# Edge-key loads on two queues, and the node stage's stores on SyncE, in a graph-network kernel

## The chip, the cores and the metric

One core of one Trainium2 chip. The metric is the device time of one execution in microseconds, lower is better. The engines are TensorE (PE in the profile), VectorE (DVE), ScalarE (ACT), GpSimd (POOL) and SyncE (SP). SP and ScalarE can issue plain DMAs, each on a queue of its own; GpSimd issues the indirect ones.

## The reference

50,000 nodes with 256 features, 25,000 edges sorted by destination, 20 attributes an edge. Two layers, each followed by a residual sum and a layer norm:

```python
row, col = src, dst
filt = silu(rbf @ Wf1 + bf1) @ Wf2 + bf2            # per edge, from its 20 attributes
agg  = segment_sum(x[col] * filt, row)              # layer 0 sums by SOURCE node
h    = silu(agg @ Wu1 + bu1) @ Wu2 + bu2
bn   = gamma * (h - mean(h)) * rsqrt(var(h) + eps) + beta
x    = layernorm(x + x + bn)
e    = relu((x[dst] - x[src]) @ theta.T + theta_b + x[src] @ phi.T + phi_b)
x    = layernorm(x + segment_max(e, dst))           # layer 1 takes the maximum by DESTINATION
```

Everything is float32.

## The kernel before

The kernel is written engine by engine: each engine has its own program, and counting semaphores order them. Inside a stage each engine runs a software pipeline (`pipeline`, L53): a list of (lag, body) pairs, where step c runs each body, in the order of the list, for tile c - lag. The order of that list is therefore the order of work on that engine. The stages follow each other:

1. Start. VectorE sets the padding of the key arrays (`s_pad`). SP then loads the keys, ten DMAs on its one queue: source and destination as sort keys (`key_i`), each again as the other end (`other_i`), and the destinations shifted by one (`next_dst`). Each is a main DMA of 127 rows of 196 words and a rest of 108 words. Behind them in SP's queue come the filter weights, 13 other weight and bias loads (`s_w_in`), the edge attributes (`attr_s`, L360, 127 rows of 196 x 20 words) and six small copies that assemble `wf1_s` (L368).
2. Counting (`sort`, first part), 49 tiles of 512 edges. VectorE builds one-hot rows of the source key, TensorE counts them (L592). VectorE waits for all ten key loads first (L995), though `split(0)` and `sort(0)` read only the source keys. GpSimd, after the weights, waits for all ten too (L455), lays out the payload words (L456 to L459), waits for the attributes and splits them into three bfloat16 parts a tile (`attr_parts`, L469 to L483).
3. Place stage (`place_edges`, from L608). TensorE waits for the weight copies, VectorE's first sums and the six `wf1_s` copies, then per tile computes the filter and looks up the edge's place; VectorE finds the place, GpSimd scatters the payload rows to `sorted0`.
4. Layer 0, 49 tiles of sorted edges; rows go to `d_sorted`, column sums to a small batch-norm step on VectorE (`bn`, 16 steps on `s_bn`), after which `shift` lets TensorE begin the node stage.
5. Node stage, 98 tiles of 512 nodes (four a partition; the last tile is shorter), six slots. SP loads x (L409) when the slot's two stores have landed; GpSimd gathers four times a tile from `d_sorted` (L541) when the same stores have landed; VectorE scales what was gathered (L1281); TensorE adds bias, 2x and the scaled rows into one of three pairs of PSUM banks (L770, L771, L775); VectorE takes the row statistics (L1292 to L1300); ScalarE takes roots (L924); VectorE inverts them (L1306, L1312); ScalarE writes both normed tables (L931, L933) and issues their two stores (L943), to `x1_tab` and `out`.
6. Layer 1, 49 tiles. SP loads edges, GpSimd gathers from `x1_tab` once all stores of the node stage have landed (L572), and scatters the last rows into `out`.

On VectorE, step c of the node stage scales tile c and then takes the statistics of tile c - 1; the inverse and the negative come ahead of both, for tile c - 2. On ScalarE the order is

```python
pipeline(act, NN + 1, SLOTS, [(1, node_stage(norm_rows)), (0, node_stage(roots)), (1, node_stage(store_nodes))])
```

Of the kernel before, what the change touches and what calls it, by code (L numbers as in the profile page):

```python
# [28 lines left out]
P = 128  # L29
# [56 lines left out]
def build(nc, x, src, dst, attr, wf1, bf1, wf2, bf2, wu1, bu1, wu2, bu2, gamma, beta,  # L86
          theta_w, theta_b, phi_w, phi_b, out):
    N, D = x.shape
    E, G = attr.shape
    KC = D // P  # L90
    NT = -(-E // TE)
    COLS = NT * SUB
# [11 lines left out]
    R = 4  # L104
    SLOTS = 6
    FAR = 3.0e38
    NN = N // (P * R)
# [7 lines left out]
    with ctx:  # L115
# [6 lines left out]
        def sem(name):  # L122
            return ctx.enter_context(nc.semaphore(name))
# [133 lines left out]
        s_const_v = sem("constants_cast")  # L257
        s_key_in = sem("keys_loaded")
# [38 lines left out]
        nd = {k: sem(f"node_{k}") for k in ("index", "cleared", "shift", "scaled", "z", "stats", "moments", "spread", "sd",  # L297
# [41 lines left out]
        def _(sp):  # L339
            sp.wait_ge(s_pad, 1)  # L340
            for tile, slot, arr in ((key_i, 0, src), (key_i, 1, dst), (other_i, 0, dst), (other_i, 1, src)):
                sp.dma_start(tile[0:FULL, slot, :],
                             arr[0:FULL * COLS].rearrange("(p t) -> p t", t=COLS)).then_inc(s_key_in, 16)
                sp.dma_start(tile[FULL:FULL + 1, slot, 0:REST],
                             arr[FULL * COLS:E].rearrange("(p t) -> p t", p=1)).then_inc(s_key_in, 16)
            sp.dma_start(next_dst[0:FULL, :],
                         dst[1:FULL * COLS + 1].rearrange("(p t) -> p t", t=COLS)).then_inc(s_key_in, 16)
            sp.dma_start(next_dst[FULL:FULL + 1, 0:REST - 1],
                         dst[FULL * COLS + 1:E].rearrange("(p t) -> p t", p=1)).then_inc(s_key_in, 16)
# [61 lines left out]
            pipeline(sp, NN + 1, SLOTS, [(0, node_stage(load_nodes))])  # L411
# [5 lines left out]
        def _(pool):  # L417
# [37 lines left out]
            pool.wait_ge(s_key_in, 16 * 10)  # L455
# [132 lines left out]
        def _(pe):  # L588
# [173 lines left out]
            pe.wait_ge(nd["shift"], 1)  # L762
# [72 lines left out]
        def _(act):  # L835
            act.wait_ge(s_w_in, 16 * 13)
# [101 lines left out]
            def store_nodes(t, rows=P, r=R):  # L938
                s = t.slot(SLOTS)
                act.wait_ge(nd["rows"], 2 * (t.n + 1))  # L940
                for table, norm in ((x1_tab, node_d), (out, node_x)):
                    to = node_tiles(table)[t.n] if rows == P else table[NN * P * R:N, :].rearrange("(p r) d -> p r d", r=R)
                    act.dma_start(to, norm[0:rows, s, 0:r, :]).then_inc(nd_out[s], 16)  # L943
# [453 lines left out]
```

## Time and profile before

| | us |
|---|---|
| median of 3 runs | 2356.32 (2354.67 to 2357.67) |
| the profiled execution: its time | 2355.09 |
| the profiled execution: its span | 2353.3 |
| TensorE busy | 1910.2 (81%) |
| VectorE busy | 1669.1 (71%) |
| GpSimd busy | 1477.2 (63%) |
| ScalarE busy | 1013.0 (43%) |

The span is what the trace covers; the execution's own time has a little more around it. Busy shares are averages over stages with different limits, so a stage is read from its own stretch. In a timeline row the first number is the start, the second the duration, then the engine (PE, DVE, ACT, POOL; SPq and ACTq are the queues of SP and ScalarE, whose rows are the issuing of a DMA and not its transfer), the line, the operation, what is written and read, and in brackets the engine's idle time before it and what ended it. Several like instructions in a row stand as one row with their count.

### The profile page before, as it was taken

To read this page: it belongs to the slowest core of one execution; us is meant where nothing else is said; L and a number is where in the kernel's file an instruction comes from. 1 tells how busy PE (TensorE), PEld (TensorE's weight loads), DVE (VectorE), ACT (ScalarE), POOL (GpSimd) and SP (SyncE) were. 2 spreads that over 40 slices of the span, in tenths; PEclk is the share of its full clock that TensorE was granted. 3 is DMA by queue.
4 is the path that set the end of the run, shared out by engine and by line. 5 is a ranking of instruction groups with operands and counts; after the bars stand their busy time and mean duration, and the time that the engine had idled before them with its cause. 6 is when DMAs were issued, how large, how long until landed. Compare 5 with 4: busy or idle time off the path is not lost.

```text
span 2353.3 us, 35305 instructions
## 1 busy us (share of the span) xinstructions
PE 1910.2 (81%) x8271; PEld 1203.0 (51%) x8271; DVE 1669.1 (71%) x5642; ACT 1013.0 (43%) x2163; POOL 1477.2 (63%) x1703
## 2 busy tenths in 40 slices
PE   3699999996999999777777777747877787787775
PEld 2488888874666666432333333315445544445542
DVE  5999999995999998777777777744444444444443
ACT  0033332222344444356767676654444444444442
POOL 2057777775444444376776767647777777777773
PEclk9999999997999999989999999978887888988887
DMA  2011111116666667269999999962333333333331
GB/s 51 31 54 63 68 67 62 63 71 180 174 181 188 178 178 227 78 219 310 311 317 320 312 316 315 307 201 81 79 85 90 93 96 97 97 98 98 99 99 48
DMA packets 242131, 353.21 MB, mean 150 GB/s; under 512 B 109307, under 2 KB 167475, under 8 KB 241962
## 3 DMA queue, kind: packets, MB, share of 16 engines
q0 software_dynamic: 65856, 141.45, 19.5%
q10 hardware_dynamic: 54004, 128.11, 14.8%
q1 hardware_dynamic: 122230, 83.20, 13.6%
q8 instruction: 15, 0.25, 0.0%
q14 instruction: 26, 0.21, 0.0%
HBM read 210.72 MB, written 180.54 MB: 166 GB/s over the span
## 4 chain that ended last, share of the span: by engine, by line
DVE 27%; issue 19%; DMA 18%; POOL 17%; PE 11%; ACT 3%; ACTq 1%; SPq 1%; DVEq 1%; POOLq 1%
POOL gathered_all L504 7%; DMA layer_all<-d_sorted,node_i 6%; DMA out_dram<-node_x_all 5%; DMA gathered_all<-in_x_dram,ends_i 4%; POOL out_dram L513 4%; POOL layer_all L541 3%; DVE msg_hot L1020 3%; POOL node_x_all L504 3%; DVE hot_lo L1025 3%; PE bank L812 3%; DVE picked L1105 3%; PE bank L814 3%; DVE pay_t L1120 2%; DVE layer_all L1206 2%; DMA node_x_all<-x_tab,ends_i 2%
## 5 line engine op out<-in xcount | busy, mean ns | idle before, releaser
L541 POOL DMA_INDIRECT layer_all<-d_sorted,node_i x392 | 391.2, 998 | 162.7 <-issue 112.8
L504 POOL DMA_INDIRECT gathered_all<-in_x_dram,ends_i x196 | 202.6, 1033 | 222.0 <-DVE ends_i L1142 170.0
L775 PE MATMUL bank<-layer_all,ident 128*128 128x512 f32 x392 | 213.1, 670 | 121.2 <-DVE layer_all L1281 121.2
L1366 DVE TENSOR_TENSOR_SCAN layer_all<-same_row,layer_all,bank 128x512 f32<-128x512 f32 x96 | 122.8, 1280 | 211.3 <-PE bank L814 211.3
L931 ACT ACTIVATE node_x_all<-bank,neg,inv 128x256 f32<-128x256 f32 x392 | 224.4, 573 | 94.5 <-DVE neg L1312 92.2
L496 POOL DMA_INDIRECT sorted<-pay_t,place_i x196 | 193.1, 985 | 88.8 <-issue 82.5
L513 POOL DMA_INDIRECT out_dram<-layer_all,tail_i x196 | 195.6, 998 | 78.9 <-issue 57.3
L504 POOL DMA_INDIRECT gathered_all<-x_tab,ends_i x196 | 188.5, 962 | 88.6 <-issue 59.4
L933 ACT ACTIVATE layer_all<-bank,neg,inv 128x256 f32<-128x256 f32 x392 | 225.7, 576 | 0.0
L504 POOL DMA_INDIRECT node_x_all<-x_tab,ends_i x196 | 185.2, 945 | 59.7 <-issue 58.2
L1281 DVE SCALAR_TENSOR_TENSOR layer_all<-layer_all,node_i,bank 128x256 f32<-128x256 f32 x392 | 161.9, 474 | 84.8 <-DMA layer_all<-d_sorted,node_i 84.5
L812 PE MATMUL bank<-h_xt,w_dst 128*128 128x512 f32 x392 | 216.0, 634 | 0.0
L771 PE MATMUL bank<-node_x_all,ident 128*128 128x512 f32 x392 | 206.8, 610 | 0.0
L814 PE MATMUL bank<-h_xt,w_src 128*128 128x512 f32 x392 | 201.3, 595 | 0.0
L775 PEld LDWEIGHTS bank<-layer_all,ident 128*128 128x128 f32 x392 | 72.5, 201 | 248.7 <-DVE layer_all L1281 187.7
L736 PE MATMUL bank<-wu_s,layer_all 128*128 128x256 f32 x784 | 181.4, 384 | 2.1 <-ACT layer_all L898 1.6
L647 PE MATMUL bank<-wf_s,h_xt 128*128 128x256 f32 x784 | 180.4, 383 | 2.1 <-issue 1.3
L725 PE MATMUL bank<-layer_all,wu_s 128*128 128x512 f32 x392 | 180.2, 603 | 0.0
L898 ACT ACTIVATE layer_all<-bank,cols 128x512 f32<-128x512 f32 x98 | 67.4, 687 | 241.3 <-PE bank L725 241.3
L736 PEld LDWEIGHTS bank<-wu_s,layer_all 128*128 128x128 f32 x784 | 145.0, 190 | 30.2 <-ACT layer_all L898 5.2
L979 ACT ACTIVATE layer_all<-layer_all,cols 128x512 f32<-128x512 f32 x98 | 70.7, 721 | 204.6 <-DVE layer_all L1366 204.6
L647 PEld LDWEIGHTS bank<-wf_s,h_xt 128*128 128x128 f32 x784 | 145.1, 190 | 21.4 <-issue 2.6
(186 smaller groups left out, 3961.9 us busy)
## 6 DMA issues: line engine op xcount, KB each, us to landing
node_x_all<-in_x_dram SPq DMA_DIRECT2D x97, 512.0 KB, 5.6
x_tab<-layer_all ACTq DMA_DIRECT2D x97, 512.0 KB, 3.6
out_dram<-node_x_all ACTq DMA_DIRECT2D x97, 512.0 KB, 5.2
edge<-sorted SPq DMA_DIRECT2D x49, 520.0 KB, 4.2
d_sorted<-layer_all ACTq DMA_DIRECT2D x49, 512.0 KB, 3.1
layer_all<-d_sorted,node_i POOLq DMA_INDIRECT x392
sorted<-pay_t,place_i POOLq DMA_INDIRECT x196, 2.5
gathered_all<-in_x_dram,ends_i POOLq DMA_INDIRECT x196
```

The lines of the kernel that those rows point to most:

```text
L496: pool.indirect_dma_start(out=table, out_offset=bass.IndirectOffsetOnAxis(ap=place_i[:, s, g:g + 1].bitcast(U32), axis=0), in_=pay_t[:, s, ...
L504: pool.indirect_dma_start(out=to[:, g, :], out_offset=None, in_=table, in_offset=bass.IndirectOffsetOnAxis(ap=idx[g], axis=0)).then_inc(do ...
L513: pool.indirect_dma_start(out=out, out_offset=bass.IndirectOffsetOnAxis(ap=tail_i[:, t.slot(4), g:g + 1].bitcast(U32), axis=0), in_=sq[:, ...
L541: pool.indirect_dma_start(out=node_d[0:rows, s, j, :], out_offset=None, in_=d_sorted, in_offset=bass.IndirectOffsetOnAxis(ap=node_i[0:rows ...
L647: mm = pe.matmul(filt_bank[j][:, (g % 2) * D:(g % 2 + 1) * D], h1[:, t.slot(2), c, g * P:(g + 1) * P], wf2_s[:, c, :], start=(c == 0), sto ...
L736: mm = pe.matmul(bank[2 + j][:, (g % 2) * D:(g % 2 + 1) * D], zt[:, s, c, g * P:(g + 1) * P], wu2_s[:, c, :], start=(c == 0), stop=(c == K ...
L771: pe.matmul(z[i], ident2[0:rows, 0:rows], node_x[0:rows, s, 2 * i:2 * i + 2, :].rearrange("p a d -> p (a d)"), start=False, stop=False)
L775: pe.matmul(z[i], ident[0:rows, 0:rows], node_d[0:rows, s, 2 * i:2 * i + 2, :].rearrange("p a d -> p (a d)"), start=False, stop=True).then ...
L812: pe.matmul(bank[5 + o][:, :], w_dst[:, c, o * P:(o + 1) * P], xt2[:, s, c, :], start=(c == 0), stop=False)
L814: mm = pe.matmul(bank[5 + o][:, :], w_src[:, c, o * P:(o + 1) * P], xt[:, s, c, :], start=False, stop=(c == KC - 1))
L931: act.activation(node_x[0:rows, s, j, :], z(j, rows), ACT.Identity, scale=inv[0:rows, s, 1, j:j + 1], bias=neg[0:rows, s, 1, j:j + 1])
L933: mm = act.activation(node_d[0:rows, s, j, :], z(j, rows), ACT.Identity, scale=inv[0:rows, s, 0, j:j + 1], bias=neg[0:rows, s, 0, j:j + 1])
```

## The change

The source-key pair stays on SP's queue with a semaphore of its own, `s_src_in`, and VectorE waits for that alone before it splits and counts; for the others it waits just before it compares neighbours (L1130), after the place stage. The other eight key DMAs are issued on ScalarE's queue, as the first thing ScalarE does. GpSimd waits for both. In the node stage SP issues the two stores of a tile, five steps behind the load of the same slot and ahead of the load in each step, and ScalarE issues none. The semaphore `shift` is dropped: TensorE waits for one more count of `s_bn` in its place, from the same VectorE instruction.

```diff
--- before.py
+++ after.py
@@ -104,6 +104,7 @@
     R = 4
     SLOTS = 6
     FAR = 3.0e38
+    BN_STEPS = 16
     NN = N // (P * R)
     TAIL = N - NN * P * R
     AHEAD = SLOTS - 1
@@ -255,6 +256,7 @@
         s_pad = sem("padding_set")
         s_const = sem("constants_made")
         s_const_v = sem("constants_cast")
+        s_src_in = sem("first_sort_keys_loaded")
         s_key_in = sem("keys_loaded")
         s_attr_in = sem("attributes_loaded")
         s_w_in = sem("weights_loaded")
@@ -294,7 +296,7 @@
         s_sum = sem("column_sums")
         s_bn = sem("batch_norm_step")
         s_bn_sd = sem("batch_norm_sd")
-        nd = {k: sem(f"node_{k}") for k in ("index", "cleared", "shift", "scaled", "z", "stats", "moments", "spread", "sd",
+        nd = {k: sem(f"node_{k}") for k in ("index", "cleared", "scaled", "z", "stats", "moments", "spread", "sd",
                                             "inv", "neg", "rows")}
         nd_in = [sem(f"node_in_{i}") for i in range(SLOTS)]
         nd_gathered = [sem(f"node_gathered_{i}") for i in range(SLOTS)]
@@ -338,15 +340,9 @@
         @block.sync
         def _(sp):
             sp.wait_ge(s_pad, 1)
-            for tile, slot, arr in ((key_i, 0, src), (key_i, 1, dst), (other_i, 0, dst), (other_i, 1, src)):
-                sp.dma_start(tile[0:FULL, slot, :],
-                             arr[0:FULL * COLS].rearrange("(p t) -> p t", t=COLS)).then_inc(s_key_in, 16)
-                sp.dma_start(tile[FULL:FULL + 1, slot, 0:REST],
-                             arr[FULL * COLS:E].rearrange("(p t) -> p t", p=1)).then_inc(s_key_in, 16)
-            sp.dma_start(next_dst[0:FULL, :],
-                         dst[1:FULL * COLS + 1].rearrange("(p t) -> p t", t=COLS)).then_inc(s_key_in, 16)
-            sp.dma_start(next_dst[FULL:FULL + 1, 0:REST - 1],
-                         dst[FULL * COLS + 1:E].rearrange("(p t) -> p t", p=1)).then_inc(s_key_in, 16)
+            sp.dma_start(key_i[0:FULL, 0, :], src[0:FULL * COLS].rearrange("(p t) -> p t", t=COLS)).then_inc(s_src_in, 16)
+            sp.dma_start(key_i[FULL:FULL + 1, 0, 0:REST],
+                         src[FULL * COLS:E].rearrange("(p t) -> p t", p=1)).then_inc(s_src_in, 16)
             sp.dma_start(wf1_left[0:G, 0, :], wf1).then_inc(s_filt_in, 16)
             for tile, w in ((wf2_s, wf2), (wu1_s, wu1), (wu2_s, wu2), (theta_n, theta_w), (phi_n, phi_w)):
                 sp.dma_start(tile[:, :, :], w.rearrange("(c p) d -> p c d", p=P)).then_inc(s_w_in, 16)
@@ -408,7 +404,14 @@
                 from_x = node_tiles(x)[t.n] if rows == P else x[NN * P * R:N, :].rearrange("(p r) d -> p r d", r=R)
                 sp.dma_start(node_x[0:rows, s, 0:r, :], from_x).then_inc(nd_in[s], 16)
 
-            pipeline(sp, NN + 1, SLOTS, [(0, node_stage(load_nodes))])
+            def store_nodes(t, rows=P, r=R):
+                s = t.slot(SLOTS)
+                sp.wait_ge(nd["rows"], 2 * (t.n + 1))
+                for table, norm in ((x1_tab, node_d), (out, node_x)):
+                    to = node_tiles(table)[t.n] if rows == P else table[NN * P * R:N, :].rearrange("(p r) d -> p r d", r=R)
+                    sp.dma_start(to, norm[0:rows, s, 0:r, :]).then_inc(nd_out[s], 16)
+
+            pipeline(sp, NN + 1, SLOTS, [(SLOTS - 1, node_stage(store_nodes)), (0, node_stage(load_nodes))])
             sp.wait_ge(s_placed1, 1)
             pipeline(sp, NT, 4, [(0, load_edges(1, l1))])
 
@@ -452,7 +455,8 @@
             pool.memset(attr_c[:, :, :, :], 0.0).then_inc(s_const, 1)
 
             pool.wait_ge(s_const, 13)
-            pool.wait_ge(s_key_in, 16 * 10)
+            pool.wait_ge(s_src_in, 32)
+            pool.wait_ge(s_key_in, 16 * 8)
             pool.tensor_copy(pay[:, 1, :, 1], other_i[:, 0, :])
             for a in range(2):
                 pool.tensor_copy(pay[:, a, :, 2], key_i[:, a, :])
@@ -759,7 +763,7 @@
                                    start=(g == 0), stop=(g == SUB - 1))
             mm.then_inc(s_sum, 1)
             pe.wait_ge(s_bn, 1)
-            pe.wait_ge(nd["shift"], 1)
+            pe.wait_ge(s_bn, BN_STEPS + 1)
 
             def node_rows(t, rows=P, r=R):
                 s = t.slot(SLOTS)
@@ -833,6 +837,16 @@
 
         @block.scalar
         def _(act):
+            act.wait_ge(s_pad, 1)
+            for tile, slot, arr in ((key_i, 1, dst), (other_i, 0, dst), (other_i, 1, src)):
+                act.dma_start(tile[0:FULL, slot, :],
+                             arr[0:FULL * COLS].rearrange("(p t) -> p t", t=COLS)).then_inc(s_key_in, 16)
+                act.dma_start(tile[FULL:FULL + 1, slot, 0:REST],
+                             arr[FULL * COLS:E].rearrange("(p t) -> p t", p=1)).then_inc(s_key_in, 16)
+            act.dma_start(next_dst[0:FULL, :],
+                         dst[1:FULL * COLS + 1].rearrange("(p t) -> p t", t=COLS)).then_inc(s_key_in, 16)
+            act.dma_start(next_dst[FULL:FULL + 1, 0:REST - 1],
+                         dst[FULL * COLS + 1:E].rearrange("(p t) -> p t", p=1)).then_inc(s_key_in, 16)
             act.wait_ge(s_w_in, 16 * 13)
             act.wait_ge(s_const, 8)
 
@@ -935,14 +949,7 @@
                     if j % 2:
                         mm.then_inc(nd["rows"], 1)
 
-            def store_nodes(t, rows=P, r=R):
-                s = t.slot(SLOTS)
-                act.wait_ge(nd["rows"], 2 * (t.n + 1))
-                for table, norm in ((x1_tab, node_d), (out, node_x)):
-                    to = node_tiles(table)[t.n] if rows == P else table[NN * P * R:N, :].rearrange("(p r) d -> p r d", r=R)
-                    act.dma_start(to, norm[0:rows, s, 0:r, :]).then_inc(nd_out[s], 16)
-
-            pipeline(act, NN + 1, SLOTS, [(1, node_stage(norm_rows)), (0, node_stage(roots)), (1, node_stage(store_nodes))])
+            pipeline(act, NN + 1, SLOTS, [(1, node_stage(norm_rows)), (0, node_stage(roots))])
             act.wait_ge(s_order, 3)
             with act.If(act.value_load(out_of_order_i[0:1, 0:1]) > 0):
                 sort(1, sort_s[1])
@@ -992,7 +999,7 @@
             dve.tensor_copy(iota_b[:, :], iota_f[:, :]).then_inc(s_const_v, 1)
             dve.tensor_copy(ident_b[:, :], ident[:, :]).then_inc(s_const_v, 1)
             dve.tensor_copy(before_b[:, :], before[:, :]).then_inc(s_const_v, 1)
-            dve.wait_ge(s_key_in, 16 * 10)
+            dve.wait_ge(s_src_in, 32)
             dve.wait_ge(s_const_v, 5)
 
             def split(a, so):
@@ -1127,6 +1134,7 @@
             split(0, sort_s[0])
             sort(0, sort_s[0])
 
+            dve.wait_ge(s_key_in, 16 * 8)
             dve.tensor_tensor(inversions[:, :], key_i[:, 1, :], next_dst[:, :], ALU.is_gt).then_inc(s_order, 1)
             dve.wait_ge(s_order, 1)
             dve.tensor_reduce(out_of_order[:, 0:1], inversions[:, :], mybir.AxisListType.X, ALU.add).then_inc(s_order, 1)
@@ -1249,7 +1257,8 @@
                                             in1=bn_tmp[:, :], op0=ALU.mult, op1=ALU.add))
             for j in range(2):
                 mm = dve.tensor_copy(shift_b[:, j, :], bn_tmp[:, :])
-            mm.then_inc(nd["shift"], 1)
+            assert steps[0] == BN_STEPS
+            mm.then_inc(s_bn, 1)
 
             def row_sums(of, t, s, rows=P, r=R):
```

## Rows read from the trace of the kernel before

**Rows 1.** Windows: stretch, length, busy us by engine, clock, DMA share, GB/s.

```profile
116.00:516.00 400.00, 394.11 (x2895) 339.09 (x2896) 393.75 (x1507) 123.22 (x244) 279.44 (x470) 1.00 0.18 63
...
1020.00:1570.00 550.00, 413.66 (x945) 164.04 (x943) 419.96 (x1818) 377.94 (x867) 372.58 (x374) 0.94 0.91 308
...
1060.00:1560.00 500.00, 382.75 (x874) 151.64 (x874) 389.89 (x1677) 346.29 (x796) 343.15 (x344) 0.95 0.92 311
```

**Rows 2.** Timeline of the first 60 us.

```profile
2.01 0.35 SPq L342 DMA_DIRECT2D key_i<-in_src_dram  x1
...
4.04 4.61 SPq L344 DMA_DIRECT2D key_i<-in_dst_dram  x1
...
27.69 0.27 DVE L1000 TENSOR_SCALAR part_i<-key_i 128x196 int32<-128x196 int32 x1 [24.05 <-DMA next_dst<-in_dst_dram]
...
29.98 0.29 SPq L360 DMA_DIRECT2D node_x_all<-in_edge_attr_dram  x1
...
35.59 0.69 ACT L840 ACTIVATE bn_mean<-before,cols 128x128 f32<-128x128 f32 x2 [31.38 <-DMA rows_b<-in_L_gnn_bf_dram]
...
38.01 0.53 POOL L456 CAST pay<-other_i 128x196 f32<-128x196 int32 x1
...
39.69 0.67 POOL L459 CAST pay<-other_i 128x196 f32<-128x196 int32 x1
```

**Rows 3.** Windows in which only keys, then only attributes, are loading.

```profile
9.00:22.00 13.00, 0.00 (x0) 0.00 (x0) 0.00 (x0) 0.00 (x0) 0.08 (x1) 1.00 0.07 21
50.00:60.00 10.00, 6.43 (x50) 4.50 (x48) 10.00 (x59) 0.00 (x0) 0.00 (x0) 1.00 0.06 27
```

**Rows 4.** Timeline, 68 to 132 us, from several engines.

```profile
68.21 9.25 SPq L368 DMA_DIRECT2D wf_s<-gathered_all  x6
...
110.37 0.51 POOL L469 COPY attr_left<-node_x_all 128x80 f32<-128x80 f32 x1 [70.01 <-DMA node_x_all<-in_edge_attr_dram]
...
113.07 0.25 POOL L475 CAST attr_c<-attr_left 128x80 bf16<-128x80 f32 x1
...
117.50 0.35 PE L608 MATMUL bank<-tot,before 128*128 128x2 f32 x2 [2.12 <-DVE shift L1049]
...
120.17 0.39 PE L629 MATMUL bank<-ident_b,attr_c 128*128 128x128 bf16 x4
...
123.29 3.72 PE L647 MATMUL bank<-wf_s,h_xt 128*128 128x256 f32 x16 [0.69 <-ACT h_xt L863]
...
130.35 1.28 DVE L1120 TENSOR_TENSOR pay_t<-bank,rows_b 128x512 f32<-128x512 f32 x2
```

**Rows 5.** Groups by line, 1060 to 1560 us: busy, mean ns | idle, releasers.

```profile
L541 POOL DMA_INDIRECT layer_all<-d_sorted,node_i x344 | 343.2, 998 | 144.7 <-issue 100.3 <-DMA out_dram<-node_x_all 43.5 <-DVE node_i L1216 0.9
...
L924 ACT ACTIVATE sd<-spread 128x8 f32<-128x8 f32 x88 | 19.4, 220 | 66.5 <-DVE spread L1300 66.5
```

**Rows 6.** Timeline of one loop of the node stage.

```profile
1200.15 0.34 ACTq L943 DMA_DIRECT2D x_tab<-layer_all  x1
...
1201.02 0.56 ACT L931 ACTIVATE node_x_all<-bank,neg,inv 128x256 f32<-128x256 f32 x1 [0.87 <-DVE neg L1312]
...
1204.63 0.24 ACT L924 ACTIVATE sd<-spread 128x8 f32<-128x8 f32 x1
...
1208.62 0.99 POOL L541 DMA_INDIRECT layer_all<-d_sorted,node_i  x1 [1.86 <-DMA out_dram<-node_x_all]
...
1218.64 1.65 DVE L1281 SCALAR_TENSOR_TENSOR layer_all<-layer_all,node_i,bank 128x256 f32<-128x256 f32 x4 [1.47 <-DMA layer_all<-d_sorted,node_i]
...
1222.90 0.34 ACTq L943 DMA_DIRECT2D x_tab<-layer_all  x1
```

**Rows 7.** Timelines at the stage's end; DMA issues with KB each, us to landing.

```profile
1544.30 0.39 SPq L397 DMA_DIRECT2D edge<-sorted  x1
...
1571.01 0.96 POOL L504 DMA_INDIRECT gathered_all<-x_tab,ends_i  x1 [24.63 <-DMA out_dram<-node_x_all]
...
next_key<-sorted SPq DMA_DIRECT2D x98, 2.0 KB, 4.0
```

## The prediction

> **What bounds the kernel now.** I read the long windows first, to see the limit of each stage; then the timeline of the first 130 us, with the idle time in brackets and what ended it; then the groups by line, the windows and the timeline of the node stage; last the end of that stage.
>
> The windows [rows 1] show two stages that this change can reach. In the place stage (116 to 516 us) VectorE is busy 393.75 of 400 us: it sets the pace, so whenever this stage starts earlier, everything behind it does. In the node stage (1020 to 1570 us) no compute engine is full; the DMA engines are busy 0.91 of the time at 308 GB/s.
>
> The start [rows 2]: VectorE's first use of the keys waits 24.05 us, until 27.69, for the last of five key loads, of which it needs only the first, issued at 2.01. SP cannot pass them faster: after the second load it stands 4.61 us in an issue. While keys alone load [rows 3] the DMA share is 0.07, one sixteenth, at 21 GB/s: one engine of 16 moves them. A load is 127 rows of 196 words, 99,568 bytes, so 4.7 us. The five come one after another, although a second one is issued while the first still moves; so they share one engine, and the first lands near 27.66 - 4 x 4.7 = 9 us.
>
> The reader should now look at the attribute load. It has 127 rows too (15,680 bytes each, 1.99 MB) and again shows one sixteenth (0.06), at 27 GB/s [rows 3]: 74 us. It is issued at 29.98 [rows 2] and GpSimd waits for it until 110.37 [rows 4]. Keys, weights and attributes thus fill one DMA engine from about 4 to 110 us without a pause. Behind the attributes in SP's queue stand the six small copies that assemble wf1_s, issued from 68.21 on [rows 4], and TensorE needs all six before L608. Today L608 runs at 117.50, after 2.12 us idle that VectorE ended; the attributes were there 7 us earlier.
>
> The node stage: the order of work on ScalarE is norm of tile t-1, roots of t, stores of t-1 (L945). So stores wait for a square root that they do not need: 66.5 us in 500, 88 tiles [rows 5]. Following one loop [rows 6]: store of t-1 issued at 1200.15; its slot's next gather starts on GpSimd at 1208.62; scale of t+5 at 1218.64, after its gather landed; VectorE then does the statistics of t+4, the roots of t+4 follow, and only then the store of t+3, at 1222.90. That is 22.75 us for four tiles, 5.69 a tile. The stretch of 500 us with these 88 tiles gives 5.68. This loop sets the rate. Two limits lie close below: GpSimd's four gathers at 998 ns and, by the gaps put down to issue (100.3 us over 344), 0.3 more each, 5.2 us a tile; and DMA, 5.68 x 0.92 = 5.2 us if it were always busy [rows 1].
>
> **Part one: keys.** Removed from SP: eight of its ten key issues, four loads of 4.7 us that all stand ahead of the weights and attributes; added to ScalarE: the same eight, ahead of its first work, which today starts at 35.59 [rows 2]. The new split of waits lets VectorE begin with the source keys. If ScalarE's queue uses the same DMA engine, its first 127 rows share it with the source rows, so these land between 9 and 9 + 4.7 = 13.7; I take 13.7, a start 14.0 earlier than 27.69. The counting stage moves with it, and L608 could run at 117.50 - 14.0 = 103.5.
>
> But that engine has the same work to do in whatever order: five key loads, the weights' share, the attributes. It still ends near 110.4, and wf1_s' six copies come behind: 120 rows of 512 bytes, 2.3 us at 27 GB/s if all are that engine's, almost nothing if they spread over many; I take 0.3, as SP could issue them all while the attributes still moved. L608 then runs at 110.7: 6.8 us gained, not 14.0. Is it the same engine? The rows show only that SP's loads of this shape always took the same one; the nearest row therefore says that the shape decides it, and I take that. The other end is that ScalarE's queue takes another engine: the source keys land at 9, the attributes 4 x 4.7 = 18.8 us earlier, and the gain is about 18.6.
>
> The Trainium skill ("DMA: Bandwidth & Descriptors", on why a DMA increments its semaphore by 16) says that 127 partitions put a DMA on one engine, and that both queues take the lowest-numbered one. By that rule the gain is 6.8, against 18.6 without it; the trace agrees on one engine, and does not show which.
>
> What could be late next: if the keys on ScalarE's queue land last, at 110.4, GpSimd's five casts (38.01 to 40.36 [rows 2], 2.35 us) come before the first attribute parts, which take from 110.37 to 113.32 [rows 4], 2.95. L629 would run at 115.7, still 4.5 before 120.17. VectorE uses the first filter output at 130.35, 3.3 us after TensorE is done with it near 127.0 [rows 4], so those 4.5 reach VectorE as up to 7.8. Gain of part one: 6.8; ends 4.5 and 18.6. ScalarE is free of its issues at the latest one load before the keys end, at 105.7; what hangs on it (z0, the weight copies) has then 5 us until 110.7. The later key wait on VectorE (before L1130, after 516 us) and TensorE's other semaphore cost nothing, the data being long there.
>
> **Part two: stores on SP.** Removed from ScalarE: two issues a tile, about 0.85 us between roots and norm (1200.15 to 1201.02 [rows 6]); VectorE's reciprocal covers most of it. Added to SP: those two, ahead of each load, with a wait for the norm rows of tile c-5. Behind that wait stands the load of c, which TensorE needs more than two tiles later. The store of t+3 no longer needs the roots of t+4. The shortest loop then runs from the store of t-1 to that of t+4: 22.75, plus 0.87 from roots to norm as today, plus 3.61 for eight norms (1201.02 to 1204.63 [rows 6]): 27.23 for five tiles, 5.45 a tile. At unchanged latencies 98 tiles gain 0.24 x 98 = 23 us. Transfers lengthen as DMA fills: 5.2 of 5.45 is 0.95 busy, and GpSimd stands at the same 0.95. If that eats everything, the gain is 0. Stores ahead of loads in one queue speak for the larger end; I take 15, about two thirds.
>
> At the end of the stage SP used to load the next layer's first edges early (1544.30), 27 us before the first gather at 1571.01, which waits for the last store. Now they come behind the last stores, and such a load takes 4.0 us [rows 7], like a store: I charge 1 us, 0 to 3.
>
> **Sum.** The profiled execution took 2355.09 (span 2353.3, 1.8 around it). 2355.1 - 6.8 - 15 + 1 = 2334.3. The median of the runs, 2356.32, lies 1.2 above it; I forecast 2335. Its own range, with part one 2 us either way and node gains of 8 to 20, is 2328 to 2345.
>
> **Rivals.**
> - DMA is full: the node stage keeps its rate. For it: 0.91 to 0.92 busy already. Against it: the loop explains 5.69 without it. Then 2356.3 - 6.8 + 1 = 2350.
> - ScalarE's queue has a DMA engine of its own for 127 rows. For it: nothing in the trace excludes it. Then 2356.3 - 18.6 - 15 + 1 = 2324; with the full 23, 2316.
> - Slower: SP becomes the queue that stalls. It waits for the landing of store c-6 to load c, and the store of c-4 stands behind that. It decides once a store takes longer than two tiles, 11.4 us, from issue to landing. At 12 us SP makes two tiles in 12 + 0.4, 6.2 a tile: 0.5 x 98 = 50 us more, 2356.3 - 6.8 + 50 = 2400. Against it: today a slot's next gather begins 8.5 us after the store's issue, and stores now go ahead of loads.
> - Nothing to see: two queues on one engine lose what the order wins (part one below 3), and DMA absorbs part two: 2353 to 2358.
>
> **Chances.** Forecast 0.5; DMA full 0.2; other engine 0.13; slower 0.07; nothing 0.1. A difference of 0.2% is 4.7 us, about what a measurement of this kernel can tell from no change. Faster: 0.5 + 0.13 + the 0.2 of a full DMA less 0.01 = 0.82; same 0.1, with 0.01 from there 0.11; slower 0.07. The range from 2316 to 2351 takes in the forecast, the full DMA and the other engine; it leaves out slower and nothing, 0.17.
>
> **What would show it.** Right: VectorE's L1000 near 14 us; attributes still landing near 110; L608 near 111, released by a DMA and not by VectorE; ScalarE's roots no longer followed by an issue; over 90 tiles in 500 us of node stage; DMA share near 0.95. Wrong: attributes landing at 92 (another engine); L608 still at 117; GpSimd's waits for stores longer than now, or SP's store issues late after the norm rows; TensorE waiting for node_x_all.

## The result and the profile after

The changed kernel takes 2314.31 us, median of 4 runs (2313.53 to 2315.25), beside 2355.68 for the kernel before on the same chip: 0.9824 of its time, interval 0.9807 to 0.9841. That is 41.4 us less, where 21 were forecast, and just below the low end of the range, 2316. The profiled execution took 2313.53, its span 2311.8.

Both parts gained, and together they make nearly the whole: the keys alone 5.4 us (e1), the stores alone 35.2 (e2). Stage by stage, by the first instructions of each in the two traces: the first node gather moves from 988.53 to 981.67 (6.9 earlier), the last from 1545.38 to 1501.53 (43.9, so 37.0 of it in the node stage), layer 1's first gather from 1571.01 to 1527.44 (43.6), the end from 2353.3 to 2311.8 (41.5). So 0.3 us went at the transition and 2.1 inside layer 1.

The start, as the timeline of the changed kernel has it (start, length, engine, line, and in brackets the idle time before and what ended it). Line numbers differ by 4 to 14 from those before: L1007 is the old L1000, L612 the old L608, L460 the old L456, L633 the old L629, L473 the old L469 and L1127 the old L1120 of [rows 2, 4]:

```profile
12.90 0.27 DVE L1007 TENSOR_SCALAR part_i<-key_i 128x196 int32<-128x196 int32 x1 [9.25 <-DMA key_i<-in_src_dram]
...
35.69 66.87 ACTq L848 DMA_DIRECT2D next_dst<-in_dst_dram  x1
...
102.65 1.28 ACT L854 ACT_TABLE_LOAD   x1 [102.65 <-issue]
...
104.69 2.08 PE L699 MATMUL bank<-wu_s,bn_mean 128*128 128x256 f32 x4 [7.04 <-ACT bn_mean L854]
...
106.80 0.42 DVE L1054 TENSOR_TENSOR bn_tmp<-bank,rows_b 128x256 f32<-128x256 f32 x1 [7.18 <-PE bank L699]
...
107.79 0.56 PE L612 MATMUL bank<-tot,before 128*128 128x2 f32 x2 [1.02 <-DVE shift L1056]
108.50 0.53 POOL L460 CAST pay<-other_i 128x196 f32<-128x196 int32 x1 [81.08 <-DMA next_dst<-in_dst_dram]
...
111.01 0.66 POOL L473 COPY attr_left<-node_x_all 128x80 f32<-128x80 f32 x1
...
114.47 0.61 PE L633 MATMUL bank<-ident_b,attr_c 128*128 128x128 bf16 x4 [1.83 <-POOL attr_c L479]
...
122.74 1.27 DVE L1127 TENSOR_TENSOR pay_t<-bank,rows_b 128x512 f32<-128x512 f32 x2
```

VectorE begins at 12.90 and not at 27.69. The reader should then look at the second row: ScalarE stands for 66.87 us in one issue, that of a last row of the keys. Until that issue is done, ScalarE cannot load its function table, and on the table hangs a chain to the place stage: ScalarE's z0, TensorE's product with wu_s, VectorE's sum and shift, TensorE's L612 at 107.79.

The node stage, first as one window (stretch, length, busy us by engine, clock, DMA share, GB/s), then GpSimd's and ScalarE's groups of the same stretch, which answer to [rows 5], then one tile as SP and ScalarE issue it, which answers to [rows 6]:

```profile
1060.00:1480.00 420.00, 335.29 (x787) 133.05 (x799) 354.98 (x1520) 317.78 (x722) 320.55 (x322) 0.98 0.97 340
```

```profile
L545 POOL DMA_INDIRECT layer_all<-d_sorted,node_i x322 | 321.3, 998 | 99.8 <-issue 88.4 <-DVE node_i L1224 6.1 <-DMA out_dram<-node_x_all 5.2
...
L938 ACT ACTIVATE sd<-spread 128x8 f32<-128x8 f32 x80 | 16.7, 209 | 55.1 <-DVE spread L1309 53.9 <-issue 1.1
```

```profile
1202.74 0.21 ACT L938 ACTIVATE sd<-spread 128x8 f32<-128x8 f32 x1 [0.16 <-DVE spread L1309]
1202.75 0.33 SPq L412 DMA_DIRECT2D x_tab<-layer_all  x1
...
1203.18 0.38 SPq L412 DMA_DIRECT2D out_dram<-node_x_all  x1
...
1203.55 0.56 ACT L945 ACTIVATE node_x_all<-bank,neg,inv 128x256 f32<-128x256 f32 x1 [0.60 <-DVE neg L1321]
...
1203.85 0.55 SPq L405 DMA_DIRECT2D node_x_all<-in_x_dram  x1
```

80 tiles in 420 us are 5.25 a tile. GpSimd needs four times 0.998 us and the 0.3 us of issue between, 5.2, and its waits for the stores have gone from 43.5 us in 500 [rows 5] to 5.2 in 420: it issues gathers almost without a gap, and so it sets the rate. The DMA engines are busy 0.97 of the time and move 340 GB/s where they moved 311 [rows 1]; always busy, they would allow 5.25 x 0.97 = 5.1 us a tile by this estimate, so that limit is close behind.

At the transition layer 1's first gather is now released by VectorE, which had waited for a next_key load behind the last stores, and not by the landing of out as in [rows 7]:

```profile
1520.69 0.39 SPq L412 DMA_DIRECT2D out_dram<-node_x_all  x1
...
1526.35 0.17 DVE L1150 SCALAR_TENSOR_TENSOR ends_i<-edge 128x8 int32<-128x8 f32 x1 [5.51 <-DMA next_key<-sorted]
...
1527.44 0.96 POOL L508 DMA_INDIRECT gathered_all<-x_tab,ends_i  x1 [24.91 <-DVE ends_i L1150]
```

### The profile page after: what moved, and what is told of

Same layout as the page of the kernel before. It is cut to its first block, busy times and chain, and to the rows that moved or that the text cites. A ratio compares the mean times of both kernels' runs of the same rounds, so it can differ in the third digit from the quotient of the medians.

```text
span 2311.8 us, 35203 instructions
## 1 busy us (share of the span) xinstructions
PE 1891.4 (82%) x8206; PEld 1195.7 (52%) x8271; DVE 1671.4 (72%) x5642; ACT 1015.0 (44%) x2163; POOL 1477.6 (64%) x1703
## 4 chain that ended last, share of the span: by engine, by line
PE 23%; POOL 21%; issue 18%; DMA 15%; DVE 12%; ACT 4%; another core or an unknown queue 4%; SPq 1%; POOLq 1%; DVEq 0%; ACTq 0%
POOL gathered_all L508 6%; DMA layer_all<-d_sorted,node_i 5%; PE bank L651 5%; DMA gathered_all<-in_x_dram,ends_i 4%; POOL layer_all L545 4%; POOL out_dram L517 4%; POOL node_x_all L508 3%; PE bank L816 3%; PE bank L818 3%; DVE layer_all L1214 3%; POOL sorted L500 2%; DMA out_dram<-node_x_all 2%; DMA node_x_all<-x_tab,ends_i 2%; PE bank L797 2%
## 5 line engine op out<-in xcount | busy, mean ns | idle before, releaser
L779 PE MATMUL bank<-layer_all,ident 128*128 128x512 f32 x392 | 201.3, 638 | 97.8 <-DVE layer_all L1290 97.7
```

The lines of the kernel that those rows point to most:

```text
L779: pe.matmul(z[i], ident[0:rows, 0:rows], node_d[0:rows, s, 2 * i:2 * i + 2, :].rearrange("p a d -> p (a d)"), start=False, stop=True).then ...
```

## The experiments

Times are medians, each beside runs of the kernel before on the same chip, and ratios are to those.

| kernel | us | ratio (95% interval) |
|---|---|---|
| e1 keys only | 2349.77 | 0.9976 (0.9966 to 0.9987) |
| e2 stores only | 2320.01 | 0.9852 (0.9837 to 0.9867) |
| e3 ScalarE's stores before roots | 2357.84 | 1.0015 (1.0005 to 1.0024) |
| e4 SP's stores after roots | 2322.17 | 0.9867 (0.9852 to 0.9883) |
| e5 e4, ScalarE kept busy | 2320.55 | 0.9859 (0.9843 to 0.9876) |
| e6 SP: load, then store | 2451.05 | 1.0406 (1.0389 to 1.0424) |
| e7 after, attribute load cut | 2302.64 | 0.9784 (0.9768 to 0.9801) |
| e8 after, all such loads cut | 2297.95 | 0.9760 (0.9743 to 0.9776) |
| e9 e4, ScalarE kept busy longer | 2321.38 | 0.9847 (0.9831 to 0.9863) |
| e10 loads held back | 2340.78 | 0.9925 (0.9909 to 0.9942) |
| e11 e8, edge loads early | 2300.61 | 0.9755 (0.9739 to 0.9772) |
| e12 loads after landing | 2358.01 | 1.0018 (1.0007 to 1.0029) |
| e13 loads and stores on ScalarE | 2351.64 | 0.9995 (0.9985 to 1.0004) |
| e14 stores on SP, loads on ScalarE | 2340.77 | 0.9949 (0.9928 to 0.9971) |

**e1 and e2: one part at a time.** e1 leaves the stores on ScalarE, e2 leaves all key loads on SP.

> Part one alone, the node stage's stores on ScalarE as before. If the two parts add up, this gives what the changed kernel's trace shows at the start: the first filter output is taken 7.6 us earlier, so about 2348. Rival: the start is worth nothing by itself because a later stage gives it back, 2355 to 2356. A DMA engine of its own for ScalarE's queue is already excluded by the trace (last keys at 108.5).

> Part two alone, key loads as before. If the parts add up: the node stage falls from 557 to 520 us between its first and last gather, less 3 us at the transition to layer 1, so about 2322. Rival: part of those 37 us needs the earlier start (for example by the clock), then 2330 or more.

Measured: 5.4 us less than before on its chip for e1, 35.2 for e2, 40.6 together, where the change has 41.4. The parts add. Part one is about as large as forecast (6.8), so nearly all of the miss is in the stores.

**e3 and e4: does the order against the roots matter?** This was the step on which part two rested. e3 keeps the stores on ScalarE and only turns the order round; e4 has them on SP, but released by ScalarE only behind the next roots.

```diff
 e3:
-            pipeline(act, ..., [(1, norm_rows), (0, roots), (1, store_nodes)])
+            pipeline(act, ..., [(1, norm_rows), (1, store_nodes), (0, roots)])
 e4, against e2:
-                sp.wait_ge(nd["rows"], 2 * (t.n + 1))
+                sp.wait_ge(nd["out"], 2 * (t.n + 1))      # raised by ScalarE behind its roots
```

> The kernel before, with ScalarE's three bodies in the order norm, stores, roots: the stores keep ScalarE's queue but no longer stand behind the next tile's roots. Theory order (the whole gain is that the stores no longer wait for the roots): 5.3 us a tile, about 2320. Theory queue (most of the gain is that stores run ahead of loads in one queue and so land sooner): landing stays near 7 us, the loop of five tiles is 27.2 us, 5.45 a tile, about 2333. Theory issue (what counts is ScalarE freed of 0.85 us a tile): no change, 2356, or slower, as the roots now stand behind two issues.

> Stores on SP ahead of the loads, but ScalarE releases them only after the next tile's roots, as before. Theory order: the loop of four tiles is back, about 2350 to 2356. Theory queue: stores land about 2 us sooner, the loop of four is 22.75 - 2 - 0.4 = 20.3, 5.1 a tile, so GpSimd's 5.2 sets the rate: about 2322, like stores on SP alone. Theory issue: also about 2322.

The order alone gains nothing (e3), and putting it back loses almost nothing (e4). e3 alone would not settle it, since it runs into a second limit. Its timeline on ScalarE:

```profile
1201.04 0.56 ACT L931 ACTIVATE node_x_all<-bank,neg,inv 128x256 f32<-128x256 f32 x1 [0.54 <-DVE neg L1312]
...
1204.20 0.60 ACT L933 ACTIVATE layer_all<-bank,neg,inv 128x256 f32<-128x256 f32 x1
1204.95 0.34 ACTq L943 DMA_DIRECT2D x_tab<-layer_all  x1
1205.38 0.39 ACTq L943 DMA_DIRECT2D out_dram<-node_x_all  x1
1205.89 0.21 ACT L924 ACTIVATE sd<-spread 128x8 f32<-128x8 f32 x1 [1.10 <-DVE spread L1300]
1206.64 0.56 ACT L931 ACTIVATE node_x_all<-bank,neg,inv 128x256 f32<-128x256 f32 x1 [0.54 <-DVE neg L1312]
```

Norms, two issues, roots, the wait for VectorE's inverse, and the next norm 5.60 us after the last one: with the issues ahead of the roots ScalarE's own chain is as slow as the old loop. So e4 is the test. In it the waits of GpSimd (engine, line, what it waited for, us in 420, times, longest) are as short as after the change:

```profile
POOL layer_all L548 <- DMA out_dram<-node_x_all: 6.4, 21, 0.3
```

**e5 and e9: is it ScalarE's time?** Both are e4 with activations into a scratch tile where the issues stood, two in e5 and three in e9, so that ScalarE has no more time than before. What they compute is not used.

```diff
+                for j in range(3):
+                    act.activation(h1[:, 0, j % 2, ...], h1[:, 1, j % 2, 0:D], ACT.Identity)
```

> The kernel of e4 (only the node stores are on the sync engine, and each is released after the next tile's roots, as before) with one thing added: two 256-column activations on ScalarE between the roots and the next norm, into a scratch tile, where the two store issues stood; they take the 0.87 us that the issues took. So it differs from the kernel before in the queue alone. Theory queue (a store lands sooner on the queue that also loads, and all of the gain is that): the time stays at e4's, 2318 to 2328. Theory ScalarE (the 0.87 us of issue lay in the loop, ahead of the norm, and all of the gain is that): the time goes back to 2345 to 2358. Both in part: the loop of four tiles in e4 is 22.1 us with 0.7 us of slack behind GpSimd; 0.42 us more ahead of the norm alone gives 5.45 to 5.5 us a tile and some 2335 to 2345.

> The kernel of e5 with three activations in the place of two, since the two took only part of the 0.87 us (a norm began some 0.8 us after its roots began there, against 1.1 to 1.2 us in the kernel before). With three it is some 1.3 us, no less than before. Theory queue: 2318 to 2328, as e4 and e5. Theory ScalarE: a norm that begins 0.42 us later or more puts the loop back to 5.5 us a tile and above: 2335 to 2358.

In e5 the two activations hide behind the wait for VectorE's inverse. In e9 they don't: a norm begins 0.92 us after the roots end, as against 0.58 in e4 and 0.99 before (means over tiles 15 to 81, from the starts and ends in the trace). The group of the three (ScalarE, same 420 us) has 240 of them, 82.3 us:

```profile
L951 ACT ACTIVATE h_xt<-h_xt 128x256 f32<-128x256 f32 x240 | 82.3, 405 | 0.5
```

The time doesn't change. e9 has the order of the kernel before and hardly more of ScalarE free than it (from a norm's end to the issue of its first store are 0.68 us there, 0.92 before); what is left of the change is that the stores come from SP's queue, with SP's loads behind them, and the gain is there.

**e6: the order in SP's queue.**

```diff
-            pipeline(sp, ..., [(SLOTS - 1, store_nodes), (0, load_nodes)])
+            pipeline(sp, ..., [(0, load_nodes), (SLOTS - 1, store_nodes)])
```

> The kernel of e2 (only the node stores on the sync engine) with the order of the sync engine's two steps turned round: first the load of tile n, which waits until the stores of tile n - 6 have landed, then the stores of tile n - 5. Nothing changes on ScalarE. Theory queue, in its form that order within the queue counts: a store is issued behind a load that waits for the store before it, some 0.5 to 1 us later than in e2, and lands behind that load's bytes: 2328 to 2345, with GpSimd waiting on the landing of out again. Theory ScalarE: the order in SP's queue costs nothing: 2318 to 2323.

131 us slower than e2, far beyond what I expected. SP waits at the load for the landing of store c-6, and store c-5, ready long before, stands behind it. The waits in 420 us, SP's and GpSimd's:

```profile
SPq L409 <- DMA out_dram<-node_x_all: 315.9, 62, 6.0
```

```profile
POOL layer_all L548 <- DMA out_dram<-node_x_all: 111.1, 60, 2.8
```

62 tiles in 420 us are 6.8 a tile. This is the slower rival of the prediction, in a kernel that differs from e2 by the order of two entries in a list.

**e10, e12, e13, e14: what of the queue?** e10 leaves the stores where they were, on ScalarE behind the roots, and only holds each load back until ScalarE has issued the next stores. e12 holds it back until these have landed. e13 puts loads and stores both on ScalarE's queue. e14 has the stores on SP and the loads on ScalarE.

```diff
 e10:
+            def after_stores(t):  sp.wait_ge(nd["out"], 2 * (t.n + 1))     # raised by ScalarE behind the issues
-            pipeline(sp, ..., [(0, load_nodes)])
+            pipeline(sp, ..., [(SLOTS - 1, after_stores), (0, load_nodes)])
 e12:
+            def after_landing(t): sp.wait_ge(nd_out[s], 32 * t.turn(SLOTS) + 32)
 e13:
+            pipeline(act, ..., [(SLOTS - 1, norm_rows), (SLOTS - 2, roots), (SLOTS - 1, store_nodes), (0, load_nodes)])
 e14:
+            pipeline(act, ..., [(SLOTS - 1, norm_rows), (SLOTS - 2, roots), (0, load_nodes)])
```

> The kernel before with one thing changed: the load of a tile on the sync engine waits not only for the landing of the stores of its slot but also until ScalarE has issued the stores of the tile after that. The stores stay on ScalarE's queue, behind the roots, and ScalarE's issues stay where they are; only the load comes behind the stores in time, as it does by itself once both are on one queue. Theory time of the load (in the kernel before a load begins 0.16 us after a landing, just as the next stores begin, and takes half of the DMA engines from them and from the gather): most of the gain comes without moving any store, 2318 to 2335. Theory one ring (bytes of two queues on a DMA engine take turns, bytes of one queue go in order, and that is the gain): 2348 to 2358.

> The kernel before with the load of a tile on the sync engine held back until the stores of the tile after its slot's have landed, not only been issued (e10). Stores on ScalarE's queue as before, nothing moved on ScalarE. Load and stores of a tile are then never under way together at all. Theory order of the bytes (what SP's one queue gives is that a load's bytes come behind the stores' bytes): 2315 to 2330, as e2. Theory one ring as such (two queues cost by being two): 2335 to 2345, no better than e10. A load some 4.5 us later than in e2 can also come too late for its own tile: above 2345 then, with TensorE waiting on the load.

> The kernel before with the node loads moved to ScalarE, each issued right behind the stores of the tile before in its turn, as the sync engine issues them in e2: again one queue for loads and stores, but ScalarE's, with three issues (some 1.4 us) a tile on ScalarE; e9 showed that 1.3 us there cost nothing. Theory order of the bytes or one ring: 2318 to 2335. Theory SP's queue (it is SP's being a queue of its own engine that counts, with no computing beside it): 2345 to 2365.

> The kernel of e2 with the node loads moved from the sync engine to ScalarE, each issued behind the next tile's roots; the stores stay on the sync engine, as in e2. So there are two queues again, as in the kernel before, but nothing else of it: no store waits for a roots instruction, and a load is issued within some 0.5 us of where e2 issues it, just behind the stores of the tile before in its turn. ScalarE has one issue a tile (0.65 us in e13), half of what e9 showed to cost nothing. Theory one ring (a load's bytes come behind the stores' bytes only if they stand in one queue; the second half of the gain): back to 2335 to 2345, with out landing 5.2 us or later after its issue, as in e10. Theory time of the load alone: 2317 to 2326, out landing as in e2, 4.6 us.

e10 gains 16.3 us, nearly half of the stores' part, without moving a store: when a load starts is a cause. Before, a load began as soon as its slot was free, which was about the time at which ScalarE issued the next stores: in 420 us, mostly between 1.8 us ahead of the issue of out and 2.2 us behind it. GpSimd's waits for the stores are 18.6 us in 420, half of the 37.9 of the kernel before in the same stretch, and the issues (KB each, median us to landing) show what is left. The wait before and in e10, then the issues of e10, then those of e9:

```profile
POOL layer_all L541 <- DMA out_dram<-node_x_all: 37.9, 33, 2.8
POOL layer_all L544 <- DMA out_dram<-node_x_all: 18.6, 24, 2.2
```

```profile
x_tab<-layer_all ACTq DMA_DIRECT2D x97, 512.0 KB, 3.4
out_dram<-node_x_all ACTq DMA_DIRECT2D x97, 512.0 KB, 5.8
```

```profile
x_tab<-layer_all SPq DMA_DIRECT2D x97, 512.0 KB, 3.7
out_dram<-node_x_all SPq DMA_DIRECT2D x97, 512.0 KB, 4.9
```

In both a load is issued right behind the second store. From another queue (e10) that store lands 5.8 us after its issue, from the same queue (e9) 4.9. A median of this view leaves out slots of which the trace lacks an increment of the semaphore (before, it has two slots of six), so the table takes every tile of the 420 us, from the issue of out to the last increment of its slot's semaphore:

| kernel | queues of stores and loads | mean us to landing of out |
|---|---|---|
| before, e1, e3, e12 | ScalarE, SP | 5.8 to 6.1 |
| e10 | ScalarE, SP | 5.7 |
| e14 | SP, ScalarE | 5.6 |
| after, e2, e4, e5, e9 | both SP, load behind the stores | 4.9 to 5.0 |
| e6 | both SP, load ahead of the stores | 5.5 |
| e13 | both ScalarE, load behind the stores | 4.5 |

Tile by tile the kernel before shows the same: out lands 6.8 us after its issue where a load is issued 0.5 to 1.5 us ahead of it (8 tiles), 5.9 where the load comes 0.5 to 1.0 behind (7), and 4.7 where it comes 1.5 to 2.5 behind (20). At 0.5 to 1.0 behind, e10 has 5.9 too (53 tiles), and e9, from the same queue, 5.0 (79). So a load right behind a store in one queue delays it less than a load beside it from another. The Trainium skill has such a rule ("DMA: Bandwidth & Descriptors", Queues, rings and completion order): each DMA engine serves the queues that have work for it in turn, packet by packet. By that rule the load of e10 takes part of the engines from the store and the load of e9 does not; these landings agree.

The landing is not the whole of it. The loop of four tiles, from an issue of x_tab over its slot's next gather to the fourth issue after it (means over the same stretch):

| us | before | e10 | e9 |
|---|---|---|---|
| issue of x_tab to landing of out | 6.2 | 6.2 | 5.4 |
| landing to the slot's next gather | 2.0 | 1.7 | 1.5 |
| gather to its scaling on VectorE | 10.1 | 9.7 | 9.9 |
| from there to the issue of x_tab, four tiles on | 4.3 | 4.4 | 4.3 |
| sum | 22.6 | 22.0 | 21.1 |

e9 is 1.5 us shorter than before, and 0.8 of that is the landing. e10 lands its stores no sooner in the mean; what it loses are the late ones (one in ten took over 7.1 us before, over 6.6 in e10), and its gathers are used 0.4 sooner.

The times of the other three don't separate the rest, but their landings in the table say that SP's queue as such does not make a store land soon (5.6 in e14, 4.5 from ScalarE's queue in e13). The times fit one theory or another (e14's 2340.77 is what one ring as such would have given, e13's 2351.64 what SP's queue would), but the traces show that each ran into a limit of its own. In e12 the load comes too late and TensorE waits for it, which its expectation had foreseen; in e14 ScalarE waits for the landing that frees the load's slot, ahead of its norms. The waits in 420 us:

```profile
PE bank L774 <- DMA node_x_all<-in_x_dram: 63.2, 42, 3.3
```

```profile
ACT node_x_all L932 <- DMA out_dram<-node_x_all: 86.5, 39, 3.7
```

In e13 out lands sooner than in any other, but three issues stand between roots and norm, and ScalarE needs 5.62 us from norm to norm (1202.44 to 1208.06):

```profile
1200.75 0.34 ACTq L936 DMA_DIRECT2D x_tab<-layer_all  x1
1201.17 0.39 ACTq L936 DMA_DIRECT2D out_dram<-node_x_all  x1
1201.75 0.64 ACTq L942 DMA_DIRECT2D node_x_all<-in_x_dram  x1
1202.44 0.56 ACT L924 ACTIVATE node_x_all<-bank,neg,inv 128x256 f32<-128x256 f32 x1 [1.75 <-issue]
...
1208.06 0.56 ACT L924 ACTIVATE node_x_all<-bank,neg,inv 128x256 f32<-128x256 f32 x1 [1.77 <-issue]
```

**e7, e8 and e11: the start and the transition.** If one DMA engine moves every load of 127 rows, cutting such a load into 112 and 15 rows should free it. e7 cuts the attributes alone, e8 the keys too. e11 is e8 with layer 1's first four edge loads issued ahead of the last stores.

```diff
+            ROWS = ((0, 112), (112, FULL))
-            sp.dma_start(attr_s[0:FULL, :, :], attr[0:FULL * COLS, :]...).then_inc(s_attr_in, 16)
+            for lo, hi in ROWS:
+                sp.dma_start(attr_s[lo:hi, :, :], attr[lo * COLS:hi * COLS, :]...).then_inc(s_attr_in, 16)
```

> The changed kernel with the load of the edge attributes cut in two, rows 0 to 111 and 112 to 126, so that its bytes do not go through the one DMA engine that all of the 127-row loads go through. Theory shared engine (the key loads of both queues wait in line at one DMA engine behind each other, and ScalarE stands 66.9 us in the issue of its last key load): that line is shorter by the attributes' bytes, the table load of ScalarE and with it the place stage start up to 4 us sooner: 2308 to 2313, against 2314.3 for the changed kernel. Rival (the line is made by the keys alone): 2313 to 2316.

> The changed kernel with all of the 127-row loads of the start cut in two in the same way (source keys, the other keys, next destinations, attributes). Theory shared engine: with the bytes of each load spread over all DMA engines, the source keys land some 8 us sooner than in the changed kernel (4 to 5 us instead of 12.9), ScalarE's issues don't block, and the place stage starts 8 to 13 us sooner: 2301 to 2307. Rival (something else sets the start of the place stage by then: the counting of the keys, the weights): 2308 to 2314.

> The kernel of e8 and one thing more: the sync engine issues layer 1's first four edge loads two steps before the end of the node stage, ahead of its last stores, and not behind them. Theory transition (layer 1 begins with a wait of 24.9 us on GpSimd that leads back to the landing of the first next_key load, issued behind the last stores): 2 to 5 us less than e8, 2293 to 2296. Rival (the first gather of layer 1 needs the landing of the last stores of x_tab anyway): as e8, 2297 to 2299.

e7 gains more than I gave it: by the ratios 0.0040 of 2355, 9.4 us, below the change, with some 4 us of uncertainty in each ratio; the traces have 6.4 of it at the start of the place stage (116.35 for 122.74). Its timeline, and then that of e8:

```profile
32.96 5.42 ACTq L850 DMA_DIRECT2D next_dst<-in_dst_dram  x1
38.47 1.28 ACT L856 ACT_TABLE_LOAD   x1 [38.47 <-issue]
...
45.47 0.25 POOL L475 COPY attr_left<-node_x_all 128x80 f32<-128x80 f32 x1
...
103.52 0.35 PE L614 MATMUL bank<-tot,before 128*128 128x2 f32 x2 [1.99 <-DVE shift L1058]
...
116.35 1.27 DVE L1129 TENSOR_TENSOR pay_t<-bank,rows_b 128x512 f32<-128x512 f32 x2
```

```profile
4.74 4.47 DVE L1013 TENSOR_SCALAR part_i<-key_i 128x196 int32<-128x196 int32 x1 [1.09 <-DMA key_i<-in_src_dram]
...
6.98 1.28 ACT L860 ACT_TABLE_LOAD   x1 [6.98 <-issue]
...
98.86 0.35 PE L616 MATMUL bank<-tot,before 128*128 128x2 f32 x2 [1.99 <-DVE shift L1062]
...
111.58 1.28 DVE L1133 TENSOR_TENSOR pay_t<-bank,rows_b 128x512 f32<-128x512 f32 x2
```

The issue that held ScalarE for 66.87 us takes 5.42 in e7, the table is loaded at 38.47 and not at 102.65, and GpSimd has the attributes at 45, not at 111. TensorE's L614 now runs at 103.52, the time that the prediction gave a place stage bound by counting alone (103.5). In e8 the source keys are used from 4.74 on and the place stage starts 11.2 us sooner than in the changed kernel (111.58 for 122.74). At 0.9760 e8 is faster than both kernels.

e11 gains nothing over e8; the first gather of layer 1 has its old releaser again, so its rival was right:

```profile
1513.85 0.96 POOL L519 DMA_INDIRECT gathered_all<-x_tab,ends_i  x1 [22.69 <-DMA out_dram<-node_x_all]
```

## Why the prediction missed

**Part one: right in size, wrong in what ends last.** The source keys were used at 12.90, forecast 13.7; the keys landed last at 108.5, forecast 110.4. Both queues do share one engine: the share of the DMA engines is 0.06, one of 16, from 50 to 60 us, while loads of both queues are still to land. The gain was forecast as 6.8; the trace has 6.9 at the end of layer 0, e1 measured 5.4. But L612 should have been released by a DMA at 110.7, and it was released by VectorE at 107.79. The copies of wf1_s were in time; what came last was ScalarE, of which I had written that it has 5 us until 110.7. It left its issue at 102.56 and needed 5.2 us for table, z0 and what hangs on it. The cover was there and it was used up. The branch for keys that land last was right: L633 at 114.47 (forecast 115.7), and VectorE 7.6 us sooner at L1127 (up to 7.8).

**Part two: the step that failed.** It reads: the store of t+3 no longer needs the roots of t+4, so the shortest loop has five tiles, and "transfers lengthen as DMA fills", so 15 of 23 us. It missed twice. The cause was another: with the wait for the roots put back (e4), and with ScalarE's time given back as well (e9), the gain stays. And the size was 37.0 where 15 was taken, since the transfer in the loop did not lengthen but shortened: over all tiles of the 420 us out lands 5.0 us after its issue, before 5.8, at a DMA share of 0.97. The 23 us stood on unchanged latencies, so even that upper end was too low. The loop of four tiles that I had measured became short enough by itself, and the rate went past 5.45 to 5.25, GpSimd's own limit. That limit stood in the prediction, as 5.2, but I had let the term end before it. 98 tiles times 5.68 - 5.25 would be 42 us; the stage with its two ends gave 37.

**What took its place.** Shown: that the stores come from SP's queue, ahead of the loads, makes the gain (e9 against before); in such a queue out lands 0.8 us sooner; and the start of the loads by itself is worth 16 us (e10). Of the 1.5 us that the loop of four tiles loses in e9, 0.8 are this landing. How the other 0.7, between the landing and the use of the next gather, hang on it is argued, not shown: no run takes them apart, e10 also keeps ScalarE's issues ahead of the norm (1.14 us from roots to norm, 0.92 in e9), and e12, e13 and e14 met other limits. Terms of one loop also don't add here: once GpSimd sets the rate, any one of them can be put back for nothing, as e4, e5 and e9 show.

**Transition and layer 1.** Charged 1 us; the gap between the last node gather and layer 1's first grew by 0.3 (25.63 to 25.91). The 2.1 us lost inside layer 1 were not foreseen. No cause is shown; from its first gather to the end layer 1 took 782.3 us before, 784.4 after and 782.5 in e7, which has the same layer 1, so they may be the spread of single executions.

**The rivals.** A full DMA did not hold the old rate: 340 GB/s moved where 311 had. An engine of its own for ScalarE's queue falls with the keys' landing at 108.5. SP as the queue that stalls did not happen here, with waits of SP for stores of 2.2 us in 420, but it is real: e6 is that rival, at 6.8 us a tile where 6.2 had been priced.

## What to carry to other kernels

Before a store is moved for the sake of the wait that it stands behind, see which loads start at the moment it is issued: a load that begins beside a store on another queue delays it (out landed after 5.7 us so, and after 5.0 with the load behind it in its own queue), and the wait for the store's landing may be the loop. On one queue, put what others wait for first and the transfer with slack behind it, and never a waiting load ahead of a ready store. When a loop shortens, follow the gain to the next engine's own time a tile before it is cut down by a feeling for contention.

## What the runs showed of the hardware

An issue can hold its engine very long: with keys and attributes on one DMA engine, ScalarE stood 66.87 us in one DMA issue and SP 42.31 in another; with the attribute load cut in two the first took 5.42 (e7). Cutting 127 rows into 112 and 15 was enough for that. The Trainium skill ("DMA: Bandwidth & Descriptors", Why a DMA increments its semaphore by 16 and not by 1) says that the number of DMA engines is the largest up to 16 that divides the slowest dimension of both sides. e7 agrees: from 24 to 32 us, while the attributes load, the DMA engines are busy 0.81 of the time and move 178 GB/s, where the changed kernel has 0.06 and 27. Three activations of 256 columns a tile on ScalarE, 82.3 us in 420, cost nothing measurable in e9, though ScalarE was then busy 383.4 us of 420.
